# Exponential scores before maximum scores in each step of an attention loop

**Profiler page.** How to read it: one execution, slowest core, us unless ns; L and a number is a source line. 1 busy time by engine, 2 the same in 40 slices (tenths; PEclk the granted TensorE clock), 3 DMA queues, 4 the chain that set the end, 5 groups by cost and what they waited for, 6 DMA issues and landing times.

```text
span 165.5 us, 2893 instructions; the slowest of 8 cores (163.9 to 165.5 us)
## 1 busy us (share of the span) xinstructions
PE 147.1 (89%) x900; PEld 102.7 (62%) x900; DVE 123.5 (75%) x468; ACT 117.9 (71%) x244; POOL 77.1 (47%) x119
## 2 busy tenths in 40 slices
PE   7998984899889999999999997999999999999920
PEld 6477652785555676675574653475588767788910
DVE  5477979477997898897867977749569539467872
ACT  4757869678869989889797476585555497874810
POOL 7408996697970514233053953517662470302020
PEclk9999999659999999999999999999999999999996
DMA  4798020200207152523320000000000000000102
GB/s 124 215 298 281 5 69 0 63 2 0 63 4 207 33 178 63 169 54 80 116 63 2 4 0 0 0 0 4 0 0 0 0 0 4 0 2 0 63 4 67
DMA packets 4242, 9.26 MB, mean 56 GB/s; under 512 B 897, under 2 KB 2178, under 8 KB 4226
## 3 DMA queue, kind: packets, MB, share of 16 engines
q1 hardware_dynamic: 3218, 5.78, 12.3%
q0 software_dynamic: 576, 2.88, 5.6%
q10 hardware_dynamic: 432, 0.39, 0.9%
HBM read 6.69 MB, written 0.52 MB: 44 GB/s over the span
## 4 chain that ended last, share of the span: by engine, by line
PE 57%; DVE 16%; ACT 11%; issue 8%; POOL 4%; POOLq 1%; DVEq 0%; ACTq 0%
PE banks L681 11%; PE banks L719 8%; PE banks L697 8%; PE banks L752 7%; PE banks L753 6%; PE banks L581 5%; DVE banks L1266 5%; PE banks L617 3%; DVE work L1323 2%; PE banks L569 2%; DVE work L1320 2%; PE banks L575 1%; DVE qrows_all L1328 1%; POOL rstd L403 1%; ACT work L983 1%
## 5 line engine op out<-in xcount | busy, mean ns | idle before, releaser
L1266 DVE CUSTOM_DVE_ANT_0 banks<-banks,later 128x128 f32<-128x128 f32 (+3 forms) x128 | 59.5, 515 | 11.1 <-PE banks L681 10.7
L924 ACT ACTIVATE probs<-banks 128x512 f32<-128x512 f32 (+1 forms) x88 | 45.8, 561 | 6.9 <-PE banks L697 6.5
L681 PE MATMUL banks<-alone_all,qT_all 128*128 128x512 f32 (+1 forms) x88 | 40.6, 465 | 2.2 <-DVE rowmax L1266 1.9
L526 POOL TENSOR_SCALAR_AFFINE_SELECT probs<-probs 128x512 f32<-128x512 f32 x32 | 20.2, 637 | 36.9 <-ACT probs L924 36.8
L697 PE MATMUL banks<-qT_exp,alone_all 128*128 128x128 f32 (+3 forms) x128 | 35.6, 338 | 0.9 <-issue 0.7
L681 PEld LDWEIGHTS banks<-alone_all,qT_all 128*128 128x128 f32 x88 | 17.5, 200 | 18.5 <-DVE rowmax L1266 12.1
L697 PEld LDWEIGHTS banks<-qT_exp,alone_all 128*128 128x128 f32 x128 | 23.6, 202 | 4.4 <-issue 1.9
L719 PE MATMUL banks<-probs,v_sb 128*32 128x128 f32 (+3 forms) x256 | 22.2, 441 | 0.7 <-DVE o_tok L1294 0.4
L1266 DVE DVE_READ_ACCUMULATOR2_ANT rowmax<- 128x1 f32 x128 | 17.7, 138 | 0.0
L403 POOL TENSOR_TENSOR rstd<-veps,neg_half 128x4 f32<-128x4 f32 x6 | 6.5, 1078 | 22.0 <-DVE veps L1189 22.0
L753 PE MATMUL banks<-alone_all,w_hi 128*128 128x512 f32 (+1 forms) x48 | 16.3, 354 | 0.0
(11 more groups left out here) (145 smaller groups left out, 276.6 us busy)
## 6 DMA issues: line engine op xcount, KB each, us to landing
ffn_f<-ffn_w SPq DMA_DIRECT2D x4, 704.0 KB, 8.5
w_hi<-ffn_w POOLq DMA_DIRECT2D x4, 704.0 KB, 5.1
alone_all<-kT_flat SPq DMA_DIRECT2D x28, 64.0 KB, 2.0
out<-x_sb SPq DMA_DIRECT2D x4, 128.0 KB, 2.0
x_sb<-x SPq DMA_DIRECT2D x1, 256.0 KB, 3.0
wqkv<-qkv_w ACTq DMA_DIRECT2D x1, 192.0 KB, 2.9
x_sb<-x ACTq DMA_DIRECT2D x1, 128.0 KB, 2.2
x_sb<-x SPq DMA_DIRECT2D x1, 128.0 KB, 2.9
```

Of the source, the lines that this page charges most:

```text
L526: nc.gpsimd.affine_select(out=diag, in_=diag, compare_op=ALU.is_ge, fill=0.0, base=0, pattern=[[0, PER], [1, P]], channel_multiplier=-1).t ...
L681: nc.tensor.matmul(banks[:, BANK_S + n % SRING, 0:len(heads) * nk], qT_max[:, u % 2, qt * P:nk], kT[:, u % KRING, heads[0]:heads[-1] + 1, ...
L924: nc.scalar.activation(probs[:, kt, heads[0]:heads[-1] + 1, 0:nq], banks[:, BANK_E + n % ERING, 0:len(heads) * nq].rearrange("p (h n) -> p ...
L1266: last = nc.vector.tensor_tensor_reduce(score, score, later[:, (TILES - 1 - qt) * P:], 1.0, MASKED, ALU.add, ALU.max, rowmax[:, b, qt, hea ...
```

**Old kernel.**

| what | before |
|---|---|
| time, median of 3 runs | 168.1 us (167.64 to 168.59) |
| the profiled execution's own time | 167.44 us |
| span of its slowest core (core 1) | 165.5 us; the 8 cores 163.9 to 165.5 us |
| mean granted PE clock of that core | 0.972 |
| busy: PE, DVE, ACT, POOL | 147.1, 123.5, 117.9, 77.1 us |
| maxima, 88 matmuls (L681) | 40.6 us, mean 465 ns |
| exponential scores, 128 matmuls (L697) | 35.6 us, mean 338 ns |
| P V, 256 matmuls (L719) | 22.2 us |
| DVE's maxima (L1266), 128 | 59.5 us, mean 515 ns, and 17.7 us to read them out |
| ACT's exponentials (L924), 88 | 45.8 us, mean 561 ns |
| the chain that ended last | PE 57%, DVE 16%, ACT 11%, issue 8%, POOL 4% |

**Computes.**

```python
x = (16, 512, 128); H = 16; HD = 8
qkv = layernorm(x) @ qkv_w.T + qkv_b            # q, k, v: (b, H, n, HD)
q, k = rope(q), rope(k)
scores = einsum('bhid,bhjd->bhij', q, k) * HD ** -0.5
attn = softmax(where(causal, -inf, scores), axis=-1)
x = x + layernorm(einsum('bhij,bhjd->bhid', attn, v) @ proj_w.T + proj_b)
h = silu((x @ w1.T) * s1) * ((x @ w2.T) * s2)
h = gelu((h @ h1.T) * t1)
h = gelu((h @ h2.T) * t2)
x = x + layernorm((h @ w3.T) * s3)
```

**Modification.** In `step`, the exponential scores are issued before the maximum scores. The order of all else is the same, as are the waits of each matmul, and the order within DVE, ACT and POOL.

```diff
             def step(s):
+                if EXP_LAG <= s < END:
+                    exp_scores(*divmod(s - EXP_LAG, STEPS))
                 if s < MAX_END:
                     max_scores(*divmod(s, STEPS))
-                if EXP_LAG <= s < END:
-                    exp_scores(*divmod(s - EXP_LAG, STEPS))
                 for name in SIDE.get(s, ()):
                     side(name)
```

**Outcome.** Change in run time: +0.76%.

| what | before | after |
|---|---|---|
| time, median of 8 runs each | 168.0 us (lowest 167.26) | 169.12 us (lowest 168.66) |
| ratio after to before, 95% interval | | 1.0076 [1.0051, 1.0101] |
| the profiled execution's own time | 167.44 us | 168.90 us |
| span of its slowest core | 165.5 us (core 1) | 167.1 us (core 5) |
| busy: PE, DVE, ACT, POOL | 147.1, 123.5, 117.9, 77.1 us | 148.0, 123.5, 117.3, 77.1 us |

The kernel became slower by about 1.3 us (0.0076 x 168.0). One of the eight runs after fell into a disturbed state with a lower clock on one half of the chip (178.65 us) and is left out of the ratio.

The account below looks back on a forecast made before the run. The prediction took PE to set the pace where the loop is dense, with zero change there. Three crossings losing 0.5 us, less 0.1 us of early gains, gave +0.4 us: 168.5 us, range 166.8 to 170.2.

Parts of the forecast that it names:

- no change as the likeliest case: Whole kernel: 168.5 us, a change within half a per cent, chance 0.38.
- PE's stream is the same length in either order where PE is full: PE-bound stretch of the loop: maxima and exponentials still alternate around bursts, so the order changes the time by zero.
- three crossings from PE to DVE behind 75 us: Where the chain returns by normalised output or residual sum: each loses one exponential step, 3 x 0.17 = 0.5 us.
- the gain from earlier exponentials: Where PE isn't full: exponentials give it matmuls while it waits for DVE's maxima, 0.1 us gained.
- the way to faster: PE's 11.7 us of waits for DVE's maxima hide over 1 us of the chain's exponentials: 166.8 us; faster 0.27.
- the way to slower: Transposes directly behind a maximum step: PE waits some 0.2 us in each of eight units, about 170.0 us; slower 0.35.

**Why the prediction was right on its sum's largest term and too low in total.**

The prediction was 168.5 us, with a range of 166.8 to 170.2 us and no change as the likeliest case. The time was 169.12 us, in the range, but the kernel is slower by 0.76 per cent (1.3 us where 0.4 was forecast), interval 0.51 to 1.01, beyond half a per cent. That the range still held it is in part luck: its upper end was worked out from transposes that would lose their cover, and nothing of that is in the traces. (That sum, 168.1 + 8 x 0.2 + 0.5, is also 170.2 and not the 170.0 us it was said to give.)

**The main cause.** In an in-order PE a step's maximum now stands behind its exponentials, and in a few steps something waits for just that maximum. Over the eight cores the traces show 1.17 us of delay at the end of the loop. Three steps (63, 74 and 85) make 0.53 us of it, each the first behind a burst of P V products, where DVE is starved for the maximum. The first step with exponentials makes 0.3 us, 0.2 us of it between cores with the same clock. Two steps in which the exponentials wait for a bank of ACT make 0.2 us in the traces; the time of the kernel with the old order in those two alone did not bear that out (ratio 1.0105 in four runs, not explained). With the old order put back in all six steps, and the new order left in the other 67 of the 73 that have both kinds, the delay was 0.05 us and the ratio 1.0012 [0.9985, 1.0039].

**That PE's stream is the same length in either order where PE is full: right.** With the new order in 67 of the 73 steps the delay at the end was 0.05 us. From the P V products of step 67 to those of step 73, with the new order in every step, the kernel took 6.35 us, as before. With the new order in steps 15 to 39 the delay at step 45 was 0.36 us, and in step 15 alone 0.29 us, so the 24 steps behind it added next to nothing. An open rest of 0.12 us lies between steps 58 and 62.

**That three crossings from PE to DVE behind 75 us cost an exponential step each, 3 x 0.17 = 0.5 us: right in place and size, in one of three not in the path.** Giving those three steps back their old order took 0.53 us away, and the new order there alone put 0.53 us in. At the first, the chain of waits has 0.37 + 0.25 us between burst and DVE where it had 0.44 us. At the third the chain of the kernel after goes by ACT's exponentials and POOL's mask, on all eight cores, and DVE's output would have let PE go on only 0.02 us sooner; with the new order in four steps alone it goes by DVE and costs the same 0.18 us. This was the largest term of the sum.

**That the gain from earlier exponentials is 0.1 us: wrong; this is the step that failed.** The prediction took PE's waits for DVE before a maximum as time that exponentials could fill, and thought only of the exponentials being ready. Where they are not, the wait of the exponentials now holds the maximum, and before it the maximum had filled that wait. In step 15 the first exponentials wait for ACT's copy of their queries, PE is idle for 0.38 us and DVE for 1.29 us. With this one step swapped, of all steps before 63, the delay at step 45 was already 0.29 us, against 0.30 with all swapped; with it alone of the early steps put back it was gone (-0.06 us). In steps 51 and 62 ACT runs a sum of 0.80 us before the exponentials that free the bank; the old order there took 0.2 us off in the trace. Instead of 0.1 us gained, these places lose 0.5 us. The rest, about 0.1 us, was not isolated.

**That 11.7 us of PE's waits for DVE were there to be filled (the way to faster): wrong.** After the change the row is 3.2 us and nothing was gained. Most of it was no idle PE, which was busy for 12.00 of 12.00 us from 64 to 76 us: the weight load behind a burst of P V products is counted as idle until the burst is through. The idle time of the weight loads of both kinds together was 22.9 us before and 23.9 us after.

**That the transposes of the split maxima would lose their cover (the way to slower): not seen.** No row of the waits after names DVE's splitting as what PE waits for. The slower outcome came another way.

**What to carry to other kernels.**

In an in-order engine that feeds two consumers, as PE here, the order within a step was free where the engine was full (6.35 us over six steps either way), and cost where a consumer was starved (0.17 to 0.18 us a place): count the few places where the chain leaves the engine just behind a burst, and price the instruction put in front. Then ask of the kind that is moved to the front when it is not ready, above all at its first use and where its consumer has other work, because all that stands behind it waits too. Three steps out of 73 made 0.53 us, and six made nearly all. The order can be chosen for each step instead of once for the loop, though here that only won back the time of the kernel before: no order tried was faster.

**What the runs showed of the hardware.**

The stretch at 1.2 GHz that follows the same wait of 2.8 us had one of two lengths, 3.4 or 6.8 us, on different cores of the same execution. In the stretch itself PE was busy (5.00 of 5.00 us from 32 to 37 us on core 1 of the kernel before, at a granted clock of 0.53), and the clock rose again behind it. A core with the long one reached step 45 later by 0.8 us (34.5 against 35.3 us with the maximum first in step 15, 34.7 against 35.5 us with the exponentials first). This is more than the order of any single step moved, so delays of a few tenths were compared place by place and over all cores, and not by one core's span.
